# A gated delta rule in f32: whole-head hinted loops, the state product merged with the turning of k, the output projection moved into the next group

## The chip, the cores and the metric

The kernel runs on one core of a Trainium2 chip. The metric is device time in microseconds for one launch that computes all that the reference computes, the lower the better. "Before" is the median of three runs. A profile is one further execution, recorded by the hardware profiler, and all rows below are from it. Engines are TensorE (PE; PEld is its weight load), VectorE (DVE), ScalarE (ACT), GpSimd (POOL) and SyncE (SP), which here only issues DMAs.

## The reference, cut to what matters

The model has two layers. The first layer's attention is a delta rule with eight memory modes, and the change touches nothing else. For each batch (4), head (8) and mode (8) a state S of 64 by 64 goes through 512 tokens; the eight modes' outputs are summed with softmax weights, multiplied by a gate and projected by Wo.

```python
def step(S, inp):
    q_t, k_t, v_t, b_g, b_beta = inp
    S = S * jnp.exp(b_g)[..., None, None]
    kv = jnp.einsum('mbhk,mbhkv->mbhv', k_t, S)
    dv = (v_t[None] - kv) * b_beta[..., None]
    S = S + k_t[..., :, None] * dv[..., None, :]
    o_t = jnp.einsum('mbhk,mbhkv->mbhv', q_t, S)
    return (S, o_t)
...
o = jnp.einsum('tmbhv,hm->bthv', ys, mode_w)
gate = jax.nn.sigmoid((x @ Wg).reshape(B, T, H, DV))
o = o * gate
return o.reshape(B, T, H * DV) @ Wo
```

All is f32. The rest (projections, two feed-forward blocks, a window attention) runs in stages before and after, each behind its own barrier.

## The kernel before, in words

**Tiling.** The work of the delta rule is 32 groups, one for each head and batch entry (head outside, batch inside). A group is 512 tokens in eight chunks of 64 (C), and one chunk is one step: 256 steps. All eight modes are worked on at once. They lie as four units (U) on two halves of the 128 partitions, so each matrix product is eight products of 64 by 64, one for each unit and half; the program's helper for it is `quads` (L907 to L912). In the profile an f32 product leaves two records, so such a run is sixteen MATMUL records.

**One step.** Within a chunk the recurrence is solved with the inverse of a 64 by 64 unit triangular matrix for each mode. Its diagonal blocks of 16 are inverted by substitution on VectorE, for a whole group ahead of time; the blocks between are filled by a Horner scheme. For step n TensorE computes, in this order:

- `back_ks`: k times the state (into the bank su_p), not in a group's first step. VectorE makes r = v - decay * that from it (`back_r`, L1187 to L1194).
- `turn_qt`: the first product of the inverse of step n+1; VectorE masks it (qt).
- `early_gram`: products of k with k and q for step n+15, 128 columns wide; VectorE multiplies with decays (ma).
- `back_w`: the inverse times r (in the first step times v). ScalarE makes u (`back_u`, scaled by the mode's weight), VectorE u2 (`back_u2`).
- `horner` (s1), the first Horner product of the inverse of n+1. VectorE adds.
- `turn_k`: k of step n+1 turned, by products with an identity into the bank kt_p (L951 to L957). ScalarE copies it into one of two buffers kt (L1050).
- `back_q`: the state times q, into the bank of outputs o_p. `back_s`: turned k times u2, the state's update, not in the last step; VectorE adds the decayed state (`back_st`).
- `horner` (s2), the second Horner product; VectorE adds.
- `back_o`: u times the attention part of ma, which ends the step's outputs.
- `decays`: six products that make the arguments of the decays of step n+16; I call the first of them (L988) the mask products. ScalarE takes exponentials.
- `horner` (s3), the third; VectorE adds, and the inverse of n+1 is done (`inv`).
- in the group's last step `back_y`: the gated outputs og times Wo. VectorE makes og ahead of the last addition of the inverse (L1278), then multiplies y with the modulation (L1284) and adds it to x (L1287).

GpSimd rotates k and q for step n+16 (L1132, L1141), decays q (L1153) and the state (L1161), and makes masks (L1146).

**Data from memory.** SP works through a list of DMAs for each group (`follow`), each behind its waits: the eight image writes of ma and the load back of that image as mblk (`bounce_m`, L821, L823), from which VectorE substitutes in the third to sixth step (L1234, L1238); loads of k and q, tables and decays for three groups ahead, in two parts; v; the write of the inverted blocks (`bounce_d`, L831) and twelve loads of them into dd (L752); the gate; and Wo (L808), which waits for y. ScalarE issues four more loads of dd, ahead of its own work in the seventh step (`fetch_d`). Table loads (L775) come only for a new head.

**Order.** The order on every engine is written out by hand, and semaphores join the engines. A wait for a semaphore stands in an engine's queue, so all that follows on that engine waits too. The loop body is sixteen steps on TensorE and GpSimd (two groups); on VectorE and ScalarE it is sixteen steps in a loop of two passes inside a loop over heads; on SP four groups.

## Time and profile before

| what | value |
|---|---|
| median of three runs | 3386.48 us (3373.28 to 3389.03) |
| the profiled execution | 3408.66 us |
| its span, first to last instruction | 3406.8 us |
| TensorE busy in the span | 2627.9 us (77%) |
| TensorE's weight loads | 2244.5 us (66%) |
| VectorE busy | 1808.2 us (53%) |
| GpSimd busy | 1624.6 us (48%) |
| ScalarE busy | 1098.5 us (32%) |
| granted TensorE clock, mean of the span | 0.915 |

The clock is a share of full speed, and in any stretch it is one of two levels, 1.2 and 2.4 GHz. An engine's busy time is the union of its instructions; a row of the timeline merges equal instructions that follow each other, and the bracket at its end is the idle time of that engine before it, with what ended it. "issue" there means that the engine waited for nothing that the profile shows. Matmul records overlap, so the time that a run takes is read from the start of one run to the start of the next, not from its length. A window is a stretch of the span, for which each engine's busy time is summed.

### The profile page before, as it was taken

The numbers are of one execution on the slowest core, as the hardware profiler recorded it, in microseconds if no ns is written. First come the engines' busy times: TensorE is split into PE (matmuls) and PEld (weight loads), VectorE is DVE, ScalarE is ACT, GpSimd is POOL, SyncE is SP. The second block draws the span as 40 slices with busy tenths as digits, with TensorE's granted clock in tenths as the row PEclk, the third lists the DMA queues.
The fourth block names the chain that finished last, engine by engine and source line by source line (L and its number), as shares of the span: only waits on it lengthen the run. The fifth ranks groups of instructions, "written<-read, shape, count | busy, mean of one in ns | idle before, by whom it ended". The sixth has DMA issues, their size and how long they took to land. (4 is left out here: it accounts for less than half of the span.)

```text
span 3406.8 us, 130602 instructions
## 1 busy us (share of the span) xinstructions
PE 2627.9 (77%) x50267; PEld 2244.5 (66%) x50267; DVE 1808.2 (53%) x4523; ACT 1098.5 (32%) x3772; POOL 1624.6 (48%) x1718
## 2 busy tenths in 40 slices
PE   4824888888888888888888888888822279879997
PEld 3303778877877777787787787788711158855554
DVE  5632556555555655565565565556566646633333
ACT  2732333333333332333333333333312136522221
POOL 0208666666666666666666666666600025500000
PEclk7967999999999999999999999999956589979999
DMA  1373332332232233233333323231200000000000
GB/s 46 148 206 78 52 72 49 55 80 49 55 75 55 49 66 65 50 68 64 57 61 65 59 50 75 53 54 31 39 7 0 0 14 0 0 20 19 18 18 12
DMA packets 565676, 173.55 MB, mean 51 GB/s; under 512 B 479392, under 2 KB 540480, under 8 KB 564544
## 3 DMA queue, kind: packets, MB, share of 16 engines
q1 hardware_dynamic: 495360, 160.76, 21.7%
q10 hardware_dynamic: 69696, 4.33, 1.4%
q8 instruction: 412, 6.75, 0.9%
q14 instruction: 208, 1.70, 0.2%
HBM read 107.83 MB, written 57.15 MB: 48 GB/s over the span
## 5 line engine op out<-in xcount | busy, mean ns | idle before, releaser
L1132 POOL TENSOR_TENSOR t<-qk,tab 128x512 f32<-128x512 f32 x544 | 680.2, 1272 | 8.5 <-DMA qk<-qk_d 8.5
L1068 ACT ACTIVATE dk<-bank,lnb 128x64 f32<-128x64 f32 x1088 | 253.3, 315 | 540.4 <-PE bank L992 526.2
L1050 ACT ACTIVATE kt<-bank 128x256 f32<-128x256 f32 x257 | 98.9, 385 | 953.3 <-PE bank L956 793.2
L1141 POOL TENSOR_TENSOR kq<-t 128x512 f32<-128x512 f32 x272 | 344.6, 1267 | 90.2 <-POOL t L1132 45.3
L911 PE MATMUL bank<-s,qt 64*64 64x64 f32 x8224 | 360.9, 222 | 14.7 <-DVE s L1213 11.8
L911 PEld LDWEIGHTS bank<-s,qt 64*64 64x64 f32 x8224 | 330.4, 139 | 36.7 <-issue 21.4
L932 PE MATMUL bank<-kq 64*64 64x128 f32 x4336 | 314.3, 283 | 33.6 <-POOL kq L1141 20.6
L1204 DVE TENSOR_TENSOR ma<-bank,dk 128x512 f32<-128x512 f32 x271 | 187.3, 691 | 203.2 <-PE bank L932 170.7
L1146 POOL TENSOR_TENSOR gm<-const,logdec 128x256 f32<-128x256 f32 x272 | 167.0, 614 | 264.0 <-PE bank L992 261.8
L1153 POOL TENSOR_TENSOR qg<-kq,dq 128x256 f32<-128x256 f32 x271 | 197.5, 729 | 190.3 <-issue 189.6
L932 PEld LDWEIGHTS bank<-kq 64*64 64x64 f32 x4336 | 259.9, 142 | 41.0 <-issue 41.0
L911 PE MATMUL bank<-dd,ma 64*64 64x64 f32 x4112 | 188.5, 229 | 107.2 <-issue 60.7
L1213 DVE TENSOR_TENSOR inv<-bank,dd 128x256 f32<-128x256 f32 x257 | 108.3, 422 | 285.7 <-PE bank L911 285.7
L969 PE MATMUL bank<-ma,u 64*64 64x64 f32 x4096 | 191.5, 228 | 84.6 <-ACT u L1058 69.5
L911 PEld LDWEIGHTS bank<-dd,ma 64*64 64x64 f32 x4112 | 158.0, 139 | 137.1 <-issue 128.0
L1213 DVE TENSOR_TENSOR s<-bank,dd 128x256 f32<-128x256 f32 x514 | 216.3, 421 | 51.7 <-PE bank L911 48.8
L1058 ACT ACTIVATE u<-bank,modew 128x64 f32<-128x64 f32 x1024 | 236.8, 320 | 9.8 <-DVE u L1209 8.2
L911 PE MATMUL bank<-u,kt 64*64 64x64 f32 x3584 | 166.3, 221 | 94.2 <-issue 81.5
L969 PEld LDWEIGHTS bank<-ma,u 64*64 64x64 f32 x4096 | 159.6, 139 | 109.9 <-issue 96.6
L2188 DVE SCALAR_TENSOR_TENSOR moe_act_moe<-bank,moe_b1c,moe_sg_moe 128x512 f32<-128x512 f32 x128 | 95.5, 750 | 214.5 <-ACT moe_sg_moe L2052 214.5
L911 PEld LDWEIGHTS bank<-u,kt 64*64 64x64 f32 x3584 | 139.2, 136 | 103.5 <-issue 103.4
L1161 POOL TENSOR_TENSOR sg<-state,gam 128x256 f32<-128x256 f32 x192 | 117.9, 614 | 168.4 <-DVE state L1221 103.1
(348 smaller groups left out, 5804.7 us busy)
## 6 DMA issues: line engine op xcount, KB each, us to landing
d_img<-xblk SPq DMA_DIRECT2D x33, 512.0 KB, 2.6
tab<-tab_d SPq DMA_DIRECT2D x128, 128.0 KB, 3.1
qk<-qk_d SPq DMA_DIRECT2D x128, 128.0 KB, 2.8
qk<-qk_d SPq DMA_DIRECT2D x256, 64.0 KB, 2.4
dd<-d_img SPq DMA_DIRECT2D x396, 32.0 KB, 2.7
tab_d<-proj_tab SPq DMA_DIRECT2D x32, 384.0 KB, 6.4
m_img<-ma SPq DMA_DIRECT2D x264, 32.0 KB, 2.4
mblk<-m_img SPq DMA_DIRECT2D x33, 256.0 KB, 3.1
```

The lines of the kernel that those rows point to most:

```text
L911: last = mm(out[rows, i * C:(i + 1) * C], lhsT[rows, i, :], rhs[rows, i, :], start=start, stop=stop)
L932: last = mm(gram_p[rows, i * P:(i + 1) * P], kq[rows, slot, i, :], kq[rows, slot:q + 1:q - slot, i, :], start=True, stop=True)
L969: last = mm(o_p[rows, c * C:(c + 1) * C], u[rows, i, :], ma[rows, slot, i, 1, :], start=(c == 0 and i == 0), stop=(i == U - 1))
L1058: last = A(u[:, i, :], w_p[:, i * C:(i + 1) * C], ACT.Copy, scale=s.modew[:, bass.ds(head, 1), i:i + 1].rearrange("p o u -> p (o u)"))
L1068: last = A(dk[:, i, :], arg_p[:, i * C:(i + 1) * C], ACT.Exp, bias=s.lnb[:, bass.ds(e, 1), i:i + 1].rearrange("p o u -> p (o u)"))
L1132: last = TTT(dst[:, :, :, :], qk[:, :, part, t].unsqueeze(2).broadcast_to([P, 2, U, C]), tab[:, part, :, t].unsqueeze(1).broadcast_to([P, ...
L1141: TTT(kq[:, slot:q + 1:q - slot, :, :], t1[:, :, :, :], t2[:, :, :, :], ALU.add).then_inc(rotd, 1)
L1146: TTT(gm[:, :, :], per_unit(s.c("upto")), scalars(s.logdec, e), ALU.mult).then_inc(gmd, 1)
L1153: TTT(qg[:, slot, :, :], kq[:, RING + slot % 2, :, :], dq[:, :, :], ALU.mult).then_inc(qgd, 1)
L1161: TTT(sg[:, :, :], st[c % 2][:, :, :], scalars(s.gam, n), ALU.mult).then_inc(sgd, 1)
L1204: TTT(ma[:, slot, :, :, :], gram_p[:, :].rearrange("p (u w c) -> p u w c", u=U, w=2), dk[:, :, :].unsqueeze(2).broadcast_to([P, U, 2, C]), ...
L1213: TTT(out[:, :, :], units(inv_p), dd[:, slot % CB, :, 0, :], ALU.add).then_inc(done, 1)
```

## The change

The diff, cut to what the prediction speaks of:

```diff
-        kt = [sb(f"kt{i}", [P, U, C]) for i in range(2)]
-        st = [sb(f"state{i}", [P, U, DV]) for i in range(2)]
+        kt = sb("kt", [P, U, C])
+        st_eye = [sb(f"state{i}", [P, U, 2, DV]) for i in range(2)]
+        st = [t[:, :, 0, :] for t in st_eye]
...
+        def hinted(eng, end):
+            return nc.Fori(0, end, engines=[eng.engine], hint_back_edge=True)
...
-                    hold(ogd, g + 1)
+                    hold(ogd, g + 2)
                     load_gate(vh_h, vh_i)
-                    hold(yp, g + 1)
+                    hold(yp, g + 2)
                     load_wo(vh_h)
...
-            with sp.Fori(0, H - 1) as h:
+            with hinted(sp, H - 1) as h:
...
-            def back_ks(g, c, slot):
-                stood(std, g * (CB - 1) + c)
-                quads(su_p, kq[:, slot, :, :], st[c % 2]).then_inc(ksp, 1)
+            def back_ks(n, g, c, slot):
+                pe.wait_ge(ktd, n)
+                if c > 0:
+                    stood(std, g * (CB - 1) + c)
+                else:
+                    stood(kgd, g * (CB - 1))
+                for i in range(U):
+                    for rows in halves:
+                        if c == 0:
+                            last = mm(ks_p[rows, i, 1, :], kq[rows, slot, i, :], s.c("eye2")[rows, :], start=True, stop=True)
+                        else:
+                            last = mm(ks_p[rows, i, :, :].rearrange("p w c -> p (w c)"), kq[rows, slot, i, :],
+                                      st_eye[c % 2][rows, i, :, :].rearrange("p w c -> p (w c)"), start=True, stop=True)
+                last.then_inc(ksp, 1)
...
-                if back and c > 0:
-                    back_ks(g, c, slot)
+                if back:
+                    back_ks(n, g, c, slot)
...
                 if back:
                     back_w(n, g, c)
+                if back and c == 0:
+                    back_y(g - 1)
                 if horners:
                     horner(qtd, h, dd[:, hslot % CB, :, 0, :], s1p)
-                    turn_k(h, hslot)
...
                 if horners:
                     horner(s1d, h, s1, s2p)
-                if back:
-                    back_o(n, c, slot)
                 decays(e + 1, g + 2, c)
                 if horners:
                     horner(s2d, h, s2, s3p)
-                if back and c == CB - 1:
-                    back_y(g)
+                if back:
+                    back_o(n, c, slot)
...
-            with pe.Fori(0, H * B // 2) as gg:
-                for par in range(2):
+            with hinted(pe, H) as head:
+                for i in range(B):
                     for c in range(CB):
-                        iteration(gg * 2 + par, par, c, True)
+                        iteration(head * B + i, i % 2, c, True)
+            back_y(H * B - 1)
...
-            def k_turned(h, par):
-                act.wait_ge(ktp, h + 1)
-                A(kt[par][:, :, :], units(kt_p), ACT.Copy).then_inc(ktd, 1)
+            def k_turned(n, g, c):
+                act.wait_ge(ksp, n + 1)
+                if c > 0:
+                    act.wait_ge(kgd, g * (CB - 1) + c)
+                A(kt[:, :, :], ks_p[:, :, 1, :], ACT.Copy).then_inc(ktd, 1)
...
+                if back and c == 0:
+                    add_y(g - 1, (bi - 1) % B)
                 if back and c < CB - 1:
                     back_u2(n)
```

The same loop form, one hinted loop over eight heads with a body of four groups, takes the place of the loops on TensorE, ScalarE, GpSimd and VectorE, and SP's gets the hint. The state's buffers hold an identity beside each unit's state, written once; one product of k with the pair gives k times the state and turned k, in one bank (ks_p, which was kt_p). There is one kt instead of two. The y product of a group and VectorE's two operations of it (now `add_y`) are made in the first step of the next group, the last one behind the loop.

On TensorE, in an inner step, from behind the first Horner product to the state product, the rows of the program are, before (kt is turned k, hide and identb the mask products, ma with u the output product):

```order
L956 MATMUL bank<-const,kq 64x64 x8
L963 MATMUL bank<-qg,state 64x64 x8
L142 REGISTER_ALU
L911 MATMUL bank<-u,kt 64x64 x8
L911 MATMUL bank<-s,qt 64x64 x8
L969 MATMUL bank<-ma,u 64x64 x8
L142 REGISTER_ALU
L988 MATMUL bank<-hide,identb 64x256 x2
L990 MATMUL bank<-gm,const 64x256 x2
L992 MATMUL bank<-qlog,pick 64x256 x2
L911 MATMUL bank<-s,qt 64x64 x8
L911 MATMUL bank<-state,kq 64x64 x8
```

and now:

```order
L972 MATMUL bank<-qg,state 64x64 x8
L142 REGISTER_ALU
L916 MATMUL bank<-u,kt 64x64 x8
L916 MATMUL bank<-s,qt 64x64 x8
L142 REGISTER_ALU
L997 MATMUL bank<-hide,identb 64x256 x2
L999 MATMUL bank<-gm,const 64x256 x2
L1001 MATMUL bank<-qlog,pick 64x256 x2
L916 MATMUL bank<-s,qt 64x64 x8
L978 MATMUL bank<-ma,u 64x64 x8
L931 MATMUL bank<-state,kq 64x128 x8
L916 MATMUL bank<-dd,ma 64x64 x8
```

The run with the identity (const,kq) is gone, the state product is 128 columns wide, and the output product (ma,u) stands behind the third Horner product (the second of the two s,qt) instead of ahead of the mask products.

On VectorE, from the second Horner addition of a group's last step into the next group's first step, the rows are, before (og is the gated output, modr the modulation, x the sum; in brackets the semaphores that are waited for):

```order
L1213 TENSOR_TENSOR s<-bank,dd 128x256 [waits s2_mm]
L1278 TENSOR_TENSOR og<-bank,gate 128x512 [waits gate_in,y_mm,o_mm]
L1213 TENSOR_TENSOR inv<-bank,dd 128x256 [waits s3_mm]
L1284 ISA [waits y_mm]
L1284 TENSOR_TENSOR bank<-bank,modr 128x512
L1287 ISA [waits y_done]
L1287 TENSOR_TENSOR x<-x,bank 128x512
L1197 ISA
L1198 TENSOR_TENSOR qt<-bank,const 128x256 [waits qt_mm]
L1202 REGISTER_ALU [waits o_mm]
L1204 TENSOR_TENSOR ma<-bank,dk 128x512 [waits gram_mm,decays]
```

and now:

```order
L1220 TENSOR_TENSOR s<-bank,dd 128x256 [waits s2_mm]
L1298 TENSOR_TENSOR og<-bank,gate 128x512 [waits gate_in,o_mm]
L1220 TENSOR_TENSOR inv<-bank,dd 128x256 [waits s3_mm]
L1204 ISA
L1205 TENSOR_TENSOR qt<-bank,const 128x256 [waits qt_mm]
L1209 REGISTER_ALU [waits o_mm]
L1211 TENSOR_TENSOR ma<-bank,dk 128x512 [waits gram_mm,decays]
L1262 TENSOR_TENSOR bank<-bank,modr 128x512 [waits y_mm]
L1265 TENSOR_TENSOR x<-x,bank 128x512 [waits y_done]
L1215 REGISTER_ALU
L1216 ISA [waits w_mm]
L1216 TENSOR_TENSOR u<-bank,ud 128x256
```

The multiplication and the addition for y have moved from ahead of the masked qt to behind ma, directly ahead of u2 (the last row). The gated output stands where it stood, ahead of the inverse; the output product that it waits for comes later on TensorE.

## Rows read from the trace of the kernel before

**Rows 1.** Windows, the delta rule's whole loop: us, each engine's busy time, clock, DMA.
```profile
356.06:2470.02 2113.96, 1787.88 (x45671) 1676.63 (x45668) 1204.85 (x3222) 668.38 (x2646) 1407.80 (x1468) 0.97 0.30 58
```

**Rows 2.** Windows, sums: stretch one, groups leaving 1 or 3, then 2, then 0.
```profile
sum 331.59, PE 290.94 PEld 270.40 DVE 174.42 ACT 110.38 POOL 239.07; mean PE 19.40 PEld 18.03 DVE 11.63 ACT 7.36 POOL 15.94
...
sum 227.11, PE 180.93 PEld 167.84 DVE 95.07 ACT 63.66 POOL 127.35; mean PE 22.62 PEld 20.98 DVE 11.88 ACT 7.96 POOL 15.92
...
sum 179.73, PE 143.30 PEld 133.50 DVE 82.87 ACT 46.37 POOL 100.80; mean PE 20.47 PEld 19.07 DVE 11.84 ACT 6.62 POOL 14.40
```

**Rows 3.** Windows, sums: stretch two, 15 even groups, then 15 odd.
```profile
sum 340.81, PE 313.98 PEld 299.25 DVE 270.68 ACT 115.50 POOL 262.93; mean PE 20.93 PEld 19.95 DVE 18.05 ACT 7.70 POOL 17.53
...
sum 372.41, PE 318.14 PEld 303.47 DVE 271.61 ACT 111.72 POOL 256.47; mean PE 21.21 PEld 20.23 DVE 18.11 ACT 7.45 POOL 17.10
```

**Rows 4.** Windows, sums: stretch three even, odd; stretch four, all 30.
```profile
sum 169.82, PE 117.71 PEld 109.15 DVE 70.74 ACT 52.69 POOL 94.43; mean PE 7.85 PEld 7.28 DVE 4.72 ACT 3.51 POOL 6.30
...
sum 142.06, PE 113.43 PEld 105.09 DVE 70.52 ACT 56.09 POOL 91.56; mean PE 7.56 PEld 7.01 DVE 4.70 ACT 3.74 POOL 6.10
...
sum 231.05, PE 206.79 PEld 191.29 DVE 98.64 ACT 72.60 POOL 151.85; mean PE 6.89 PEld 6.38 DVE 3.29 ACT 2.42 POOL 5.06
```

**Rows 5.** Timeline, SP's queue and VectorE: start, us, engine, line, out<-in, idle before.
```profile
1490.38 2.08 SPq L808 DMA_DIRECT2D wo<-in_L_attn_Wo  x2
1500.44 0.34 SPq L823 DMA_DIRECT2D mblk<-m_img  x1
...
1503.98 0.19 DVE L1234 TENSOR_TENSOR prod<-bank,mblk 128x30 f32<-128x30 f32 x1 [2.54 <-DMA mblk<-m_img]
```

**Rows 6.** Timeline, TensorE, a step without long waits.
```profile
1441.83 0.63 PE L911 MATMUL bank<-s,qt 64*64 64x64 f32 x16
...
1442.46 0.68 PE L969 MATMUL bank<-ma,u 64*64 64x64 f32 x16
1442.94 0.30 PE L988 MATMUL bank<-hide,identb 64*64 64x256 bf16 x2
...
1443.59 0.66 PE L911 MATMUL bank<-s,qt 64*64 64x64 f32 x16
1444.06 0.66 PE L911 MATMUL bank<-state,kq 64*64 64x64 f32 x16
1444.89 0.70 PE L911 MATMUL bank<-dd,ma 64*64 64x64 f32 x15 [0.17 <-issue]
```

**Rows 7.** Timeline, ScalarE and TensorE, a seventh step, even group.
```profile
1472.10 0.38 ACT L1050 ACTIVATE kt<-bank 128x256 f32<-128x256 f32 x1 [4.73 <-issue]
...
1473.45 0.68 PE L969 MATMUL bank<-ma,u 64*64 64x64 f32 x16 [1.73 <-ACT u L1058]
```

**Rows 8.** Windows, sums: group-end steps with back edge (15), without (16).
```profile
sum 192.17, PE 130.88 PEld 120.72 DVE 77.00 ACT 37.71 POOL 82.81; mean PE 8.73 PEld 8.05 DVE 5.13 ACT 2.51 POOL 5.52
...
sum 124.91, PE 110.91 PEld 101.22 DVE 72.67 ACT 38.67 POOL 81.52; mean PE 6.93 PEld 6.33 DVE 4.54 ACT 2.42 POOL 5.09
```

**Rows 9.** Timeline, TensorE, across a back edge.
```profile
1415.65 1.16 PE L1000 MATMUL bank<-wo,og 128*128 128x128 f32 x8
1419.55 0.68 PE L911 MATMUL bank<-dd,ma 64*64 64x64 f32 x16 [2.74 <-issue]
1420.03 1.07 PE L932 MATMUL bank<-kq 64*64 64x128 f32 x16
1420.91 0.66 PE L911 MATMUL bank<-vh,inv 64*64 64x64 f32 x16
```

**Rows 10.** Timeline, VectorE, end of a group.
```profile
1484.46 0.69 DVE L1287 TENSOR_TENSOR x<-x,bank 128x512 f32 x1 [0.16 <-DVE bank L1284]
```

**Rows 11.** Timeline, TensorE, a gap inside a run of sixteen.
```profile
1503.84 0.39 PE L911 MATMUL bank<-u,kt 64*64 64x64 f32 x7 [1.77 <-issue]
```

**Rows 12.** Waits, TensorE: who waited for whom, us, times, longest.
```profile
PE bank L911 <- issue: 160.8, 162, 3.2
```

**Rows 13.** Page, queues: packets, MB, share of 16 engines.
```profile
q8 instruction: 412, 6.75, 0.9%
```

82 lines of the change are left out of this document (37 added, 45 removed).

## The prediction

> **What bounds the kernel now.** I read the page first, then windows, because the page's averages mix stages. The loop of the delta rule, from the first mask product (L988) of its first step to that of its last, takes 2113.96 us: 255 steps of 8.29 us, in which TensorE is busy 1787.88 us, VectorE 1204.85 and GpSimd 1407.80 [rows 1]. No engine fills it, so something is waited for. To find what, I cut every group of eight steps at four events and summed the stretches over groups 1 to 30 of 32.
>
> Stretch one runs from the mask products of the eighth step of the group before to the first substitution product (L1234), in the group's own third step. Its sums are those of the 15 groups whose number leaves 1 or 3 when divided by 4 (22.1 us each), of the 8 that leave 2 (28.4) and of the 7 that leave 0 (25.7) [rows 2]; a round of four has a mean of 24.6. Stretch two goes on to the group's last substitution operation, in the sixth step: 22.7 us in the 15 even groups, 24.8 in the 15 odd ones [rows 3]. Stretch three goes to the mask products of the seventh step, 11.3 us even and 9.5 odd, and stretch four to those of the eighth, 231.05 / 30 = 7.7 [rows 4]. Together 66.5 us a group; 32 of them make the loop.
>
> Then I looked in each stretch for what ends last. In stretch one it is SP's list. SP comes to the output weights at 1490.38, some nine us into the stretch, has the image's load out at 1500.44, and VectorE, idle for 2.54 us, gets its first product at 1503.98 [rows 5]. That is an odd group, with TensorE already waiting for nothing of its own; groups that leave 2 have eight table loads of a new head ahead of the same list. Stretch two is TensorE's steps. In it a step loses twice to VectorE and ScalarE: from the state product (1444.06) to the next product (1444.89) are 0.83 us where a run of sixteen takes 0.47 (1443.59 to 1444.06), the rest being the wait for the inverse, and from the second Horner product (1441.83) to the output product (1442.46) are 0.63 [rows 6]. Stretch three is a chain of copies in even groups: ScalarE stands until the image lands and it has issued four DMAs (4.73 us idle), copies the turned k, scales u, and TensorE's output product waits 1.73 us for u [rows 7].
>
> **The change, part by part.** *Loops.* TensorE's body grows from 16 steps to 32, so 15 back edges become 7, hinted. A boundary step with a back edge takes 192.17 / 15 = 12.8 us, one without 124.91 / 16 = 7.8 [rows 8]: 5.0 us, of which 2.74 are TensorE's own gap behind the y product [rows 9]. But 8 of the 15 open groups that leave 2, where SP's list ends at 28.4 anyway: nothing there. The 7 others open groups that leave 0, and remain, with a hint; SP's back edge is there as well. Bounds: nothing, or down to the list's 22.1. I take 23.7 for 25.7, nearer the list, if a hint on all five engines does what its name says.
>
> *One product of 128 columns for two of 64.* A run of sixteen records (an f32 product leaves two) of 64 columns takes 0.47 us [rows 6], one of 128 columns 0.88 (1420.03 to 1420.91) [rows 9]. So 0.94 becomes 0.88: 0.06 us less in seven steps of eight. The Trainium skill (TensorE: Matmul & The Clock Gate, section Back-to-back issue gap) has about 60 cycles for anything up to 64 columns and 134 for 128; by that the merged product would cost 0.09 us more, and the change would lose 21 us over 224 steps where I count 13 won. The rows say 29 and 55 ns a record, and decide. The copy of turned k (0.38 us [rows 7]) now follows the state product of its own step and VectorE's kg, instead of coming a step early. TensorE has three runs (0.47, 0.88, 0.47) before the state update can want it, and that update waits for u2 behind the third of them: covered, except where ScalarE is held, in the seventh step.
>
> *The output product behind the third Horner product.* Its 0.47 us now cover the inverse's addition, and u has two runs more: 0.36 and 0.16 us a step go. Given back: the third Horner product has only the mask set (0.65, from 1442.94 to 1443.59) between it and the second, which I put at 0.1, and the state update stands a run closer to u2, 0.05. Net 0.35 a step; bounds 0 and 0.52. GpSimd's 1407.80 / 255 = 5.5 us a step, with its waits, lies below the 6.4 that this leaves.
>
> *The y product in the next group's first step.* VectorE's two operations of it, 0.69 us each with 0.16 between [rows 10], leave the group's end and come ahead of u2, behind y (1.16 us [rows 9]). The gate's operation (as large, 0.69) now waits for an output product that comes last, ahead of the inverse. I expect TensorE to wait 0.85 us for the inverse and 1.7 for u2 in the first step. These waits lie in stretch one. TensorE's path through it is 21 runs of 0.47, five of 0.88, three mask sets of 0.65, y at 0.9, these waits and 0.8 for VectorE's steps at its end, 20.5 us together; 1.3 of code loads make 21.8, against the list's 22.1: as long as each other, so the later of the two makes 22.6. SP now waits for y in the first step before the output weights; y is done some six us into the stretch, and SP comes there after nine, so the list isn't held. Cover gone, each us would count 24 times.
>
> *Code.* A gap of 1.77 us stands inside a run of sixteen equal products that wait for nothing [rows 11]; I read it as TensorE waiting for its program. Line 911 has 162 such waits, 160.8 us [rows 12]; without the 15 back edges' 2.74 these are 120 us, 0.3 for each of the 412 loads of program that the busiest queue of that kind made [rows 13]. The new loop has 8% fewer TensorE instructions a step (346 for 375, counted in the program), and they fall in other places. Bounds: 8% of 120, 10 us, gained or, if all stood where this one stands, far more lost. I take 0.6 a group gained in stretch two: the odd groups, where such gaps stand, are 2.1 us longer there than the even ones, and I let about half of that, over both kinds, be spread to where it is covered.
>
> **The sum**, per group. Stretch one: (0.5 + 0 + 0.5 - 2.0) / 4 = -0.25. Stretch two: three steps by 0.35 and 0.06, and 0.6: -1.85. Stretch three: from the copy's start to the output product are 1.35 us now (1472.10 to 1473.45 [rows 7]) and a run more to the mask products, 1.82; it would be 0.38, a hand-over of 0.1 and two runs, 1.42; so -0.4, and -0.5 in odd groups: -0.45. Stretch four: -0.35, -0.06 and -0.1 of code: -0.5. Together -3.05 us, by 32 groups -98. The profiled execution took 3408.66 us, 22 more than the median of the three runs, 3386.48; 98 less is 3311 for it and **3288** for the median.
>
> **Rivals.** (a) *The hints do nothing.* Then groups that leave 0 keep 25.7 and the heavier first step, 26.2 for 23.7: 8 by 2.5 is 20 us, 3308. For it: nothing in these rows shows a hint. Against: nothing either; it is what the diff asks for.
>
> (b) *The first step becomes the bound.* If TensorE's path there is 1.5 us longer than I added up, stretch one takes 24.1 and 25.2 us: 24 groups by 1.5 is 36 us, 3324; with 3 us, 3360. For it: the two waits are estimates, and VectorE's queue is served in order. Against: the list has hidden such things so far.
>
> (c) *Code loads land where TensorE has just been let go; slower.* Place: the loop's loads, 8% fewer than 412, some 380. Price: now about 0.3 us each, as worked out above; up to the 1.77 of [rows 11]. At 0.56 the gain is used up (380 by 0.26 is 99); at 0.8 they cost 190 us more than now, and the kernel takes 92 us more: 3478. For it: with fewer other waits there is less for a load to hide behind. Against: places are as good as drawn by lot, and there are fewer. The Trainium skill (Runtime: NRT & Kernel Launch, section Instruction fetch mechanics) calls the crossing of a 16 KiB block mostly hidden; by that this rival would cost nothing, and the 19 us above (0.6 a group) would not be won. The row shows a gap where nothing else can be waited for, so here the trace speaks against it.
>
> (d) *All of it comes through.* Steps of 6.35 us with 0.6 of loads make stretch two 19.7 (-4.1), three -1.2, four -1.0, one -0.6: 6.9 by 32 is 220 us, 3166. For it: GpSimd would allow it. Against: stretches one and three are chains of DMAs.
>
> **How the numbers follow.** Forecast 0.42, (a) 0.12, (b) 0.20, (c) 0.12, (d) 0.14. The range reaches from the slower half of (d), 3200, to 3390, which takes in (a), (b) and the beginning of (c); (c)'s rest and (d)'s better half are left out. A measurement of this kernel tells about 0.5% (17 us) from no change. Slower by more is (c) but for its beginning, 0.10; within is that and (b)'s far end, 0.07; faster 0.83.
>
> **What would show it.** Right: steps without a load of 6.3 to 6.5 us; stretch one unchanged at 22 and 28 us with VectorE idle for the image; output products that no longer wait for u; in the seventh step the state update waiting for the copy. Wrong: VectorE's y operations, not the image, ending stretch one; TensorE's gaps inside runs longer than 1 us more often; GpSimd without idle time at a step over 6.5 us.

## The result, and the profile after

The changed kernel takes **3363.6 us** (median of seven runs, 3355.85 to 3371.07); the kernel before takes 3386.17 in seven runs. The ratio is 0.9934, 95% interval 0.9916 to 0.9953: 22.6 us less, where the forecast was 98 less. The sign was right and the size wrong by 75 us.

The profiled execution of the changed kernel took 3365.89 us, near its median. These are the windows that answer to [rows 1 to 4]: first the whole loop, then the sums of stretch one (groups leaving 1 or 3, leaving 2, leaving 0), stretch two (even, odd), stretch three (even, odd) and stretch four, with the mask products now on L997.

```profile
358.50:2426.95 2068.45, 1746.22 (x42088) 1600.43 (x42085) 1205.00 (x3223) 687.23 (x2647) 1401.07 (x1467) 0.97 0.31 59
...
sum 337.29, PE 294.12 PEld 268.06 DVE 184.18 ACT 111.24 POOL 240.81; mean PE 19.61 PEld 17.87 DVE 12.28 ACT 7.42 POOL 16.05
...
sum 203.28, PE 168.76 PEld 152.37 DVE 98.90 ACT 66.22 POOL 131.08; mean PE 21.10 PEld 19.05 DVE 12.36 ACT 8.28 POOL 16.39
...
sum 179.27, PE 142.99 PEld 131.89 DVE 84.91 ACT 50.46 POOL 108.70; mean PE 20.43 PEld 18.84 DVE 12.13 ACT 7.21 POOL 15.53
...
sum 365.09, PE 313.40 PEld 289.43 DVE 272.54 ACT 117.42 POOL 261.01; mean PE 20.89 PEld 19.30 DVE 18.17 ACT 7.83 POOL 17.40
...
sum 346.21, PE 315.77 PEld 288.17 DVE 268.80 ACT 122.97 POOL 266.71; mean PE 21.05 PEld 19.21 DVE 17.92 ACT 8.20 POOL 17.78
...
sum 167.21, PE 106.21 PEld 96.70 DVE 63.88 ACT 50.82 POOL 86.76; mean PE 7.08 PEld 6.45 DVE 4.26 ACT 3.39 POOL 5.78
...
sum 139.90, PE 98.81 PEld 91.11 DVE 62.21 ACT 51.11 POOL 84.59; mean PE 6.59 PEld 6.07 DVE 4.15 ACT 3.41 POOL 5.64
...
sum 216.45, PE 206.19 PEld 190.83 DVE 98.98 ACT 76.32 POOL 140.09; mean PE 6.87 PEld 6.36 DVE 3.30 ACT 2.54 POOL 4.67
```

Divided by the groups, and with a second trace of the kernel before (its run comes last among the experiments):

| us per group | before, [rows 2 to 4] | before, second trace | forecast | after |
|---|---|---|---|---|
| stretch one, leaving 1 or 3 (15) | 22.1 | 21.9 | 22.6 | 22.5 |
| stretch one, leaving 2 (8) | 28.4 | 28.4 | 28.4 | 25.4 |
| stretch one, leaving 0 (7) | 25.7 | 25.4 | 23.7 | 25.6 |
| stretch two, even and odd | 23.8 | 23.4 | 21.9 | 23.7 |
| stretch three, even and odd | 10.4 | 10.1 | 9.9 | 10.2 |
| stretch four | 7.7 | 7.5 | 7.2 | 7.2 |

What TensorE waits for changed hands. These rows group its matrix products by form: busy us and mean ns, then the idle time ahead of them and what ended it. First the kernel before (second trace):

```profile
L911 PE MATMUL bank<-s,qt 64*64 64x64 f32 x8224 | 361.5, 223 | 12.5 <-DVE s L1213 10.9 <-issue 0.4
...
L969 PE MATMUL bank<-ma,u 64*64 64x64 f32 x4096 | 192.3, 228 | 80.2 <-ACT u L1058 69.0 <-issue 10.4
...
L911 PE MATMUL bank<-dd,ma 64*64 64x64 f32 x4112 | 187.2, 228 | 104.0 <-issue 57.6 <-DVE inv L1213 21.7 <-DMA dd<-d_img 7.5
...
L911 PE MATMUL bank<-u,kt 64*64 64x64 f32 x3584 | 166.8, 222 | 88.3 <-issue 72.7 <-DVE u L1209 15.5
```

then the changed kernel:

```profile
L916 PE MATMUL bank<-s,qt 64*64 64x64 f32 x8224 | 362.8, 226 | 42.5 <-DVE s L1220 35.2 <-issue 3.7
...
L931 PE MATMUL bank<-state,kq 64*64 64x128 f32 x3584 | 251.3, 274 | 17.9 <-issue 17.9
...
L916 PE MATMUL bank<-dd,ma 64*64 64x64 f32 x4112 | 180.0, 222 | 57.7 <-issue 29.5 <-DVE inv L1220 19.6 <-DMA dd<-d_img 5.2
...
L916 PE MATMUL bank<-u,kt 64*64 64x64 f32 x3584 | 162.0, 226 | 127.0 <-ACT kt L1061 73.2 <-DVE u L1216 42.5 <-issue 10.8
```

The output product (ma,u) lost its 69 us of waiting for u, as forecast. The state update (u,kt) got 73 us of waiting for the copy of turned k and 27 more for u2. The timeline shows both places, in TensorE's, VectorE's and ScalarE's rows of one group: its first step (from 1519.89), and its seventh (from 1572.86).

```profile
1521.22 0.68 PE L916 MATMUL bank<-dd,ma 64*64 64x64 f32 x16 [0.65 <-DVE inv L1220]
...
1523.17 1.16 PE L1009 MATMUL bank<-wo,og 128*128 128x128 f32 x8
1524.26 0.68 PE L916 MATMUL bank<-dd,qt 64*64 64x64 f32 x16
1526.27 0.68 PE L916 MATMUL bank<-u,kt 64*64 64x64 f32 x16 [1.33 <-DVE u L1216]
...
1524.37 0.70 DVE L1262 TENSOR_TENSOR bank<-bank,modr 128x512 f32<-128x512 f32 x1 [0.79 <-PE bank L1009]
1525.10 0.69 DVE L1265 TENSOR_TENSOR x<-x,bank 128x512 f32<-128x512 f32 x1
1525.71 0.42 DVE L1216 TENSOR_TENSOR u<-bank,ud 128x256 f32<-128x256 f32 x1
...
1573.80 0.79 PE L972 MATMUL bank<-qg,state 64*64 64x64 f32 x16
1578.02 0.77 PE L916 MATMUL bank<-u,kt 64*64 64x64 f32 x16 [3.43 <-ACT kt L1061]
...
1575.25 1.98 ACTq L754 DMA_DIRECT2D dd<-d_img  x4
1577.40 0.38 ACT L1061 ACTIVATE kt<-bank 128x256 f32<-128x256 f32 x1 [6.34 <-issue]
```

In the seventh step ScalarE stands until the image has landed, issues four DMAs, and only then copies k, while TensorE has all else done at 1574.6. The wait costs clock too: in the windows 1571.50 to 1574.50 and 1578.02 to 1581.40 TensorE is busy throughout, and its granted clock is 1.00 in the one and 0.57 in the other, mostly the lower level, behind the wait:

```profile
1571.50:1574.50 3.00, 3.00 (x84) 2.95 (x80) 2.53 (x6) 0.00 (x0) 2.88 (x3) 1.00 0.30 119
1578.02:1581.40 3.38, 3.38 (x54) 3.07 (x56) 0.85 (x2) 0.83 (x5) 0.28 (x1) 0.57 0.46 18
```

A back edge still stops TensorE, hint or not, here ahead of the first step of a group that leaves 0:

```profile
1649.02 0.66 PE L978 MATMUL bank<-ma,u 64*64 64x64 f32 x16
1653.31 0.93 PE L929 MATMUL bank<-const,kq 64*64 64x64 f32 x16 [3.63 <-issue]
```

### The profile page after: what moved, and what is told of

Its sections match the earlier page's. It is cut to its first block and busy times, and to the rows that moved or that the text cites. A ratio compares the mean times of both kernels' runs of the same rounds, so it can differ in the third digit from the quotient of the medians.

```text
span 3363.0 us, 123038 instructions
## 1 busy us (share of the span) xinstructions
PE 2586.1 (77%) x46675; PEld 2167.2 (64%) x46675; DVE 1810.3 (54%) x4527; ACT 1116.9 (33%) x3771; POOL 1619.3 (48%) x1718
## 5 line engine op out<-in xcount | busy, mean ns | idle before, releaser
L916 PEld LDWEIGHTS bank<-s,qt 64*64 64x64 f32 x8224 | 314.1, 140 | 132.3 <-issue 131.3
L916 PE MATMUL bank<-s,qt 64*64 64x64 f32 x8224 | 362.8, 226 | 42.5 <-DVE s L1220 35.2
L931 PE MATMUL bank<-state,kq 64*64 64x128 f32 x3584 | 251.3, 274 | 17.9 <-issue 17.9
L916 PE MATMUL bank<-dd,ma 64*64 64x64 f32 x4112 | 180.0, 222 | 57.7 <-issue 29.5
L931 PEld LDWEIGHTS bank<-state,kq 64*64 64x64 f32 x3584 | 206.5, 137 | 20.9 <-issue 20.9
L1196 DVE TENSOR_TENSOR bank<-bank,gcol 128x256 f32<-128x256 f32 x224 | 96.9, 433 | 208.4 <-PE bank L931 208.4
```

The costliest lines, as they stand in the source:

```text
L916: last = mm(out[rows, i * C:(i + 1) * C], lhsT[rows, i, :], rhs[rows, i, :], start=start, stop=stop)
L931: last = mm(ks_p[rows, i, :, :].rearrange("p w c -> p (w c)"), kq[rows, slot, i, :], st_eye[c % 2][rows, i, :, :].rearrange("p w c -> p (w ...
```

## The experiments

Each ratio is to runs of the kernel before on the same chip; in brackets its 95% interval. 0.001 is 3.4 us, and "against the changed kernel" is the difference to 0.9934; with the two intervals it is good to some 10 us. The slot runs below show that the same code at another place can differ by more, 19 to 46 us, so such a difference is the size of a part only as far as the rows of its waits bear it out. The runs are from several chips and times, beside which the kernel before has medians of 3369.7 to 3386.2 us, so two traces can differ by some 16 us for that alone. My theory: the loops and the inner steps gave what they should or more, and the first and seventh steps took it back. Its rivals: SP's list or the chain of DMAs sets the end anyway; the places of the program's loads, which every edit moves, made the difference.

### Three waits taken away, one at a time

**y_later**: y goes into the state product's bank, free in the first step behind the copy of turned k, so u2 comes first.

```diff
-        y_p = su_p
+        y_p = ks_bank
...
-                if back and c == 0:
-                    add_y(g - 1, (bi - 1) % B)
                 if back and c < CB - 1:
                     back_u2(n)
+                if back and c == 0:
+                    scale_y(g - 1, (bi - 1) % B)
```

> The changed kernel with one thing moved: the y product goes into the bank of the state product (free between the turned k's copy in a group's first step and the state product of its second), so VectorE takes u2 first and scales and adds y behind it; TensorE's state update no longer waits for y's operations. Theory (the first step took back what the loops gave): the wait of 1.33 us for u2 in the first step goes, some 0.2 of it comes back behind the second Horner step, 1.1 us a group. It counts where the image isn't what ends stretch one: in groups that leave 0 and 3 (VectorE comes 2.5 and 1.2 us after the image's landing), 16 groups, 18 us, so about 3346. If nothing but the first step set the pace, 32 by 1.1, 35 us, 3329. Rival (the list of SP ends stretch one in every group): within 8 us of 3364, with VectorE idle for the image in all four kinds of group.

Measured 0.9870 [0.9846, 0.9895], 22 us less than the changed kernel: the theory's 18. The 42.5 us for u2 are gone; in groups leaving 1 and 2 VectorE still begins its substitution 0.02 us behind the image's landing (medians), so there the list held the stretch.

**copy_first**: ScalarE copies k and makes u before it waits for the image.

```diff
-                if (back or g == -1) and c == 6:
-                    fetch_d(g + 1, not back)
                 if back:
                     k_turned(n, g, c)
                     back_u(n, head, g, c)
+                if (back or g == -1) and c == 6:
+                    fetch_d(g + 1, not back)
```

> The changed kernel with ScalarE's work of the seventh step in another order: copy of the turned k, u, and then the wait for the image with its four DMAs (in the changed kernel these stand first). Theory (the copy behind the image costs the seventh step): TensorE's state update of that step stops waiting for the copy (73 us in all in the changed kernel's trace), and the wait goes to the eighth step's first product that needs the four DMAs' data; from the last substitution operation that product starts 15.1, 13.5, 14.2 and 11.2 us now (groups leaving 0, 1, 2, 3) and the data land at 12.2, 11.1, 11.4 and 9.7, so 1.5 to 2.9 us a group are there to gain; where SP's list follows without slack (groups leaving 1) nothing of it counts, so some 5.6 us in four groups, 45 us, 3319. Rival (the chain of DMAs from the image sets the end anyway, and the copy was only what stood at the end of it): within 10 us of 3364.

Measured 0.9811 [0.9790, 0.9833], 42 us less: the theory's 45. The wait went where it was expected, to the first product that needs the DMAs' data (rows of copy_first as above):

```profile
L916 PE MATMUL bank<-dd,ma 64*64 64x64 f32 x4112 | 179.9, 222 | 107.3 <-DMA dd<-d_img 54.3 <-issue 30.4 <-DVE inv L1220 19.2
...
L916 PE MATMUL bank<-u,kt 64*64 64x64 f32 x3584 | 158.2, 222 | 56.5 <-DVE u L1216 42.5 <-issue 13.9
```

It is 54 us there for 73. TensorE's busy time in the loop fell too, from 1746 to 1722 us, the loop's clock going from 0.97 to 0.99.

**list_late**: SP loads the gate and the output weights behind the image of M.

```diff
                 bounce_m(g + 1, par)
+                hold(ogd, g + 1)
+                load_gate(h, i)
+                hold(yp, g + 1)
+                load_wo(h)
```

> The changed kernel with four of SP's loads moved: the gate's two and the output weights' two are issued behind the image of M, for the group itself, not ahead of it for the next group (the first group's output weights are loaded twice). They take 2.9 us of the list. Theory (in groups that leave 1 and 2 SP's list ends stretch one): stretch one of groups leaving 2 falls from 25.4 to about 22.5, where VectorE's own work ends it, those leaving 1 from 22.5 to 22.0, the others stay: 8 by 2.9 and 8 by 0.4, 26 us, 3338. Rival (the list has the time, TensorE's first steps end stretch one): within 8 us of 3364, and stretch one as before the move.

Measured 0.9850 [0.9828, 0.9871], 28 us less: the theory's 26 in sum, though only 2.1 of the 2.9 us stood in stretch one of the groups leaving 2 (25.4 to 23.3); the rest came in the other stretches.

### The hint

**nohint**: `hint_back_edge=False`, nothing else.

> The changed kernel with its loops as they are, of 32 steps, and no hint on any of the five. Theory (a hint does nothing here that shows): the boundary step with the back edge stays at 13.4 us, TensorE's gap behind the output product at 3.6 us, and the time within 8 us of 3364. Rival (the hint spares part of it): that step takes 9.4 and the 5.0 us that a back edge took before, 14.4, 7 us in all; or, if it spares all of the load of the loop's first code, more.

Measured 0.9950 [0.9931, 0.9969], 5 us more, within what can be told. TensorE's gap at the back edge is 3.68 us for 3.57 (means of seven), its boundary step 14.0 for 13.5 (medians). The hint left TensorE's back edge as it was.

### The parts of the change, alone and undone

**loops_alone** and **merged_alone** are the kernel before with one part of the change.

```diff
-            with pe.Fori(0, H * B // 2) as gg:
-                for par in range(2):
+            with hinted(pe, H) as head:
+                for i in range(B):
```

> The kernel before with the loops alone changed: bodies of 32 steps, 7 back edges for 15, hinted on all five engines. Forecast as put (groups that leave 2 end stretch one with SP's list at 28.4 us, back edge or not; those that leave 0 gain up to 2 us by the hint): 0 to 16 us, 0.995 to 1.000 of the kernel before. Rival (each of the eight back edges that go takes its 5.0 us along, and the list of those groups comes earlier with them): 24 to 40 us, 0.988 to 0.993.

Measured 0.9881 [0.9844, 0.9918]: 40 us less, the rival's range, not the forecast's. Stretch one of groups leaving 2 is this sum over its 8 groups in loops_alone, 25.1 us each for 28.4:

```profile
sum 200.71, PE 171.50 PEld 156.21 DVE 94.05 ACT 68.83 POOL 128.85; mean PE 21.44 PEld 19.53 DVE 11.76 ACT 8.60 POOL 16.11
```

In groups leaving 0 it is 24.5 us, for 25.7 and 25.4 in the two traces of before. The list is not independent of the back edge: its issues that took over 0.2 us more than is usual for their line lost 4.2 us a group there before (3.7 in the second trace) and lose 2.7 without it, and the first image write starts 14.6 us into the stretch for 17.0 (16.6).

The second part is the merged product with its copy, in loops of 16 steps and with the output product and y as before:

```diff
-                if back and c > 0:
-                    back_ks(g, c, slot)
+                if back:
+                    back_ks(n, g, c, slot)
...
-                    turn_k(h, hslot)
```

> The kernel before with the state product and the turned k as one product of 128 columns alone (one copy of turned k, taken in its own step; loops of 16 steps, output product and y where they were). Forecast as put: 13 us less, and the seventh step's state update waits for the copy; 0.995 to 1.005. Rival, from the run with the output product in its old place, whose inner steps were as short as the changed kernel's: the merged product stands where only the state product stood, between the third Horner product and the first use of the inverse, so it takes the inverse's wait (37.5 us in the trace of before) and, with 8% fewer instructions on TensorE, some 20 us of code loads with it: 13, 37 and 20, less some 1.1 us in each seventh step, 35: about 35 us less, 0.987 to 0.992.

Measured 0.9850 [0.9823, 0.9876]: 51 us less, a little past the rival's range and far from the forecast's. The inverse's wait is gone without the output product's move, 4.7 us for 21.7 (rows of merged_alone; those of before stand above):

```profile
L916 PE MATMUL bank<-dd,ma 64*64 64x64 f32 x4112 | 177.7, 222 | 17.0 <-DMA dd<-d_img 6.4 <-DVE inv L1222 4.7 <-issue 4.4
...
L916 PE MATMUL bank<-u,kt 64*64 64x64 f32 x3584 | 161.6, 227 | 28.8 <-ACT kt L1062 16.1 <-DVE u L1218 6.7 <-issue 5.7
```

The copy's wait is only 16 us here, for 73 in the changed kernel: of the 33 writes of the image, 5 took over 3.5 us to land here and 22 there (more on that below, with the place of the code). Against the second trace of before, TensorE is busy for 43 us less in the loop, its waits for VectorE are 33 and those for ScalarE 53 us less, and its "issue" waits 77 us more. So the gain did not come from waits for the program, and a part of it may be the image's earlier landing.

**two_products** takes the 128-column product apart again, as two of 64 columns in the same place.

```diff
-                            last = mm(ks_p[rows, i, :, :].rearrange("p w c -> p (w c)"), kq[rows, slot, i, :],
-                                      st_eye[c % 2][rows, i, :, :].rearrange("p w c -> p (w c)"), start=True, stop=True)
+                            mm(ks_p[rows, i, 0, :], kq[rows, slot, i, :], st_eye[c % 2][rows, i, 0, :], start=True, stop=True)
+                            last = mm(ks_p[rows, i, 1, :], kq[rows, slot, i, :], st_eye[c % 2][rows, i, 1, :], start=True, stop=True)
```

> The changed kernel with the product of 128 columns taken apart again: two of 64 columns each, state and turned k, into the same bank and in the same place. Theory (the rows: a run of sixteen records of 64 columns takes 0.47 us, of 128 columns 0.88): 0.06 us a step more, 224 steps, up to 13 us more than the changed kernel, 0.997 of the kernel before; in the trace the two runs take 0.94 for 0.88. Rival (about 60 cycles for anything up to 64 columns and 134 for 128): 0.09 us a step less, up to 21 us less, 0.987.

Measured 1.0207 [1.0187, 1.0227], 92 us more than the changed kernel: far past both. The product itself does what the rows said, 0.93 us a step for 0.88 (first start to the next product's start, medians). Most of the rest stands in "issue" waits, 211 us in the loop for 146 (gaps of over 0.1 us). I read them as waits for the program, but the number of loads does not set them: it is 396 here for 364 on the busiest queue of that kind, while loops_alone has 396 as well and 135 us of such gaps. Ahead of and inside this product they are 30.4 and 48.4 us for 17.9:

```profile
L932 PE MATMUL bank<-state,kq 64*64 64x64 f32 x3584 | 251.1, 220 | 48.6 <-issue 48.4
L931 PE MATMUL bank<-state,kq 64*64 64x64 f32 x3584 | 247.8, 223 | 30.4 <-issue 30.4
```

**o_early** puts the output product back ahead of the masks in all steps, **o_early_eighth** in the eighth alone.

```diff
+                if back:
+                    back_o(n, c, slot)
                 decays(e + 1, g + 2, c)
                 if horners:
                     horner(s2d, h, s2, s3p)
-                if back:
-                    back_o(n, c, slot)
```

> The changed kernel with the output product back in its old place, behind the second Horner product and ahead of the mask products, in all steps. Theory (its place is what the inner steps gained by): TensorE waits again for u (0.16 us) and for the inverse (0.36) in each inner step, less 0.15 given back: 0.35 us in six steps of a group; in the eighth the gate's operation gets its input sooner, so the first step loses its wait for the inverse, 0.6 us. Net 1.5 us a group, of which groups that wait for SP's list (those leaving 1 and 2) hide the part in stretch one: 30 to 48 us more than the changed kernel, 1.003 to 1.008 of the kernel before. Rival (the inner steps gained by where the code loads now fall, not by this): within 10 us of the changed kernel, 0.990 to 0.997.

> The changed kernel with the output product back ahead of the mask products in the eighth step of a group alone. Theory (there it holds up the gate's operation and by that the inverse): the first step's wait for the inverse goes from 0.63 to about 0.1 us and half a microsecond of lower clock with it; with all steps changed back it was 18 us, and all of it came from this one step: 0.986 to 0.990 of the kernel before. Rival (it came from the six inner steps): the changed kernel's time, 0.991 to 0.996.

Measured 0.9881 [0.9860, 0.9901] and 0.9917 [0.9891, 0.9943]: 18 and 6 us less than the changed kernel. The first lies far below the theory's range, and below the rival's by less than its interval: at this place of the code the old order is not dearer in the inner steps. The second lies in its rival's range, and its interval reaches into the theory's, so it does not tell the two apart. In o_early the inverse's wait does not come back, nor u's:

```profile
L978 PE MATMUL bank<-ma,u 64*64 64x64 f32 x4096 | 183.4, 227 | 20.1 <-issue 17.8 <-ACT u L1071 1.8
L916 PE MATMUL bank<-dd,ma 64*64 64x64 f32 x4112 | 182.6, 224 | 44.3 <-issue 28.7 <-DMA dd<-d_img 6.3 <-DVE inv L1222 5.3
```

**y_at_end** makes y and VectorE's two operations at the group's end again, with the output product ahead of the masks in the eighth step.

```diff
-                if back and c == 0:
-                    back_y(g - 1)
...
+                if back and c == CB - 1:
+                    back_y(g)
```

> The changed kernel with the output product y and VectorE's two operations of it back at the end of their own group, and in the eighth step the output product ahead of the mask products (the gate's operation needs it there). Theory (the first step lost by the move what it gained by fewer back edges): the first step without a back edge falls from 9.35 to about 7.7 us; in groups leaving 0 and 3 that counts, in the others the image ends the stretch: 16 by 1.4, 22 us less than the changed kernel, 0.987. Rival (y had to wait at the group's end for its gate, as it did before, and the move only changed where): within 8 us of the changed kernel, 0.991 to 0.996.

Measured 0.9726 [0.9709, 0.9742], 70 us less than the changed kernel, three times what I expected. The first step without a back edge takes 6.9 to 7.5 us for 9.3 to 9.4 (medians by kind of group). 0.9881 by 0.9850, the loops' and the merged product's parts, is 0.973, as if the output product's place in the inner steps added nothing to them and y, with the eighth step's output product, had taken back all that is missing from the changed kernel's time. But these are four kernels, each with its code in other places.

### Is it the step or the place of the code?

Of those 70 us the waits for u2 and the inverse explain some 48 (42.5 to 12.3 and 19.6 to 1.5), of which 22 come back as waits ahead of the Horner products (35.2 to 57.3). Four runs put TensorE's loop at fixed places of a fetch block, with y in the first step (first) and at the end (end). A fetch block is what one load of program brings, some 16 KB (6.75 MB in 412 loads, [rows 13]), and a slot is an instruction's place in it.

```diff
-            return nc.Fori(0, end, engines=[eng.engine], hint_back_edge=True)
+            return nc.Fori(0, end, engines=[eng.engine], hint_back_edge=True, head_slot={pe.engine: 128})
```

> The changed kernel, with the first instruction of TensorE's loop put at slot 0 of a fetch block; nothing else differs, so the block boundaries lie at other products. Place theory (the 64 us between y in the first step and y at the group's end are mostly where the code loads fall): this kernel and the one at slot 128 differ from each other, or from the changed kernel, by 20 us or more. Step theory (y's place in the step itself costs the 64 us): both within 12 us of the changed kernel, 0.990 to 0.997 of the kernel before.

> As the one before it, with the loop's first instruction at slot 128. Place theory: 20 us or more away from the changed kernel or from slot 0. Step theory: 0.990 to 0.997 of the kernel before.

> The changed kernel with y back at the group's end (and the eighth step's output product ahead of the masks), the first instruction of TensorE's loop at slot 0. Step theory: 0.969 to 0.978 of the kernel before, and the same at slot 128. Place theory: the mean over the two slots lies less than 35 us below the mean of the changed kernel at the same slots, and the two differ by 20 us or more.

> As the one before it, at slot 128. Step theory: 0.969 to 0.978. Place theory: 20 us or more away from slot 0 or from the run without a fixed slot (0.9726).

| place | y in the first step | y at the end | difference |
|---|---|---|---|
| as it falls | 0.9934 | 0.9726 | 0.0208 |
| slot 0 | 0.9952 [0.9936, 0.9969] | 0.9772 [0.9748, 0.9795] | 0.0180 |
| slot 128 | 0.9896 [0.9874, 0.9918] | 0.9863 [0.9839, 0.9887] | 0.0033 |

Neither theory alone holds. y in the first step was the slower at all three places, by 47 us in the mean; but the same instructions differ by 19 and by 46 us between places, and the difference is 11 us at one of them. So y's move (with the eighth step's output product) costs something between 11 and 70, and part of the 70 belongs to the place of the code.

The stretches tell more. In one and four together, where y, VectorE's operations of it and the eighth step's output product stand, the traces with y in the first step are longer by 7 us (as it falls), 4 (slot 0) and 10 (slot 128), summed over groups 1 to 30. In two and three, where none of these instructions stands, they are longer by 56 and 54 us and shorter by 7. What holds at all three places is small; whether the rest is an after-effect of the first step or the place of the code is not shown.

One way in which a place may act can be read from the traces: the image of the inverted blocks, for which ScalarE stands in the seventh step, lands sooner or later. The page of the profile gives the median time from issue to landing, for slot 0 and then slot 128 with y at the end:

```profile
d_img<-xblk SPq DMA_DIRECT2D x33, 512.0 KB, 2.6
d_img<-xblk SPq DMA_DIRECT2D x33, 512.0 KB, 4.2
```

Most landings fall into two bunches, 2.6 to 3.3 and 4 to 5 us, and what goes with the second is a load of program. In the 20 traces, 244 image writes had a 16 KB load of the busiest instruction queue under way at their issue or beginning in the next 2.1 us; 237 of them took 3.5 us or more, with a median of 4.5. Of 143 with no such load in their first 2.6 us, 8 took that long, and the median is 2.65; of the 273 with a load that began between, 48. Where the loads fall changes with the loop's slot. In end_slot0 and end_slot128 stretch three takes 8.6 us behind a quick landing (37 groups) and 10.7 behind a slow one (23), and 6 groups of the one run and 17 of the other have a slow one: by this estimate, 11 by 2.1, that is some 23 of the 31 us between the two. TensorE's own "issue" gaps do not account for it, 157 us in the faster and 138 in the slower. With y in the first step slot 0 has fewer slow landings (9 of 33 for 21) and is the slower all the same, by its stretches one and two, so this isn't the only way.

### Together

**all_three** joins y_later, copy_first and list_late, with the eighth step's output product ahead of the masks. **best** takes y_at_end, copy_first and list_late; **best_o** has the output product ahead of the masks in all steps besides. Their edits are those above.

> The changed kernel with the three moves together (y in the bank of the state product, behind u2; the turned k's copy and u ahead of ScalarE's wait for the image; the gate's and the output weights' loads behind the image of M), and in the eighth step the output product ahead of the mask products. Singly the three took 21, 42 and 28 us off the changed kernel. Theory (the three bounds stand at different places and each hid the others' rest): at least their sum, 91 us, and up to 20 more for the first step's wait for the inverse: 0.961 to 0.967 of the kernel before, steps of all kinds at 6.4 to 8 us but for those with a back edge or a wait for the image's parts. Rival (one of them, the DMA chain from the image, sets the group's length, and the savings overlap): about 50 us, 0.979.

> The changed kernel with y and its operations back at the group's end (and the eighth step's output product ahead of the masks), the turned k's copy and u ahead of ScalarE's wait for the image, and the gate's and the output weights' loads behind the image of M. Singly these took 70, 42 and 28 us off the changed kernel. Theory (they stand at three different places; the first and the third both shorten stretch one and overlap): 110 to 140 us less than the changed kernel, 0.952 to 0.962 of the kernel before. Rival (as with the three moves tried before, the sum of some 110 us gave 75: the code loads of the new places take back a third): 0.962 to 0.970.

> The kernel with the three moves (y at the group's end, the copy ahead of the image, the loads behind the image of M: 0.9636 of the kernel before), with the output product back behind the second Horner product in all steps. Theory (its place in the inner steps gives nothing, the merged product covers the inverse's wait either way): 0.957 to 0.970, the spread that the places of the code alone make. Rival (the forecast's reading, 0.35 us in each of six inner steps): 0.976 or more.

Measured 0.9710 [0.9693, 0.9728], 0.9636 [0.9608, 0.9663] and **0.9523 [0.9503, 0.9542]**: 76, 101 and 139 us less than the changed kernel. The first two stay behind the sums of their parts (91 and 140). best_o, median 3219.77 us, is the fastest kernel of all, 158 us below the kernel before on its chip (3377.99); it lies below the range that I had expected. Its waits beside those of best:

```profile
L915 PE MATMUL bank<-s,qt 64*64 64x64 f32 x8224 | 353.8, 220 | 45.8 <-issue 30.2 <-DVE s L1220 9.2
...
L915 PE MATMUL bank<-dd,ma 64*64 64x64 f32 x4112 | 179.4, 223 | 52.7 <-DMA dd<-d_img 27.6 <-issue 18.0 <-DVE inv L1220 3.3
L915 PE MATMUL bank<-u,kt 64*64 64x64 f32 x3584 | 157.3, 223 | 19.3 <-DVE u L1216 11.2 <-issue 7.8
```

In best the first two wait 28.9 us for VectorE's sum and 47.4 for the image's parts. So with the output product ahead of the masks the kernel is 38 us faster here, as it was 18 in o_early. Either could be the place of the code alone. But for the forecast's gain of some 58 us by the later place to hold, the places would have to make up 76 and 96 us.

### The kernel before, once more

**before_again** is the kernel before, unchanged.

> The kernel before, unchanged, for a second trace of it. The first trace's execution took 22 us more than the median of its runs. Theory (an execution's own spread, in transfers and code loads, not in TensorE's work): TensorE's busy time in the loop within 10 us of the first trace's 1788 us, the loop 2085 to 2115 us for 2114, the difference in waits for code and for the image. Rival (the first trace is the rule): loop within 5 us of 2114, all stretches as in the first trace.

Measured 0.9997 [0.9979, 1.0016]; its loop:

```profile
356.60:2436.19 2079.59, 1779.64 (x45671) 1670.71 (x45667) 1203.08 (x3222) 666.48 (x2646) 1405.87 (x1467) 0.97 0.31 59
```

TensorE's work is the same to 8 us, the loop is 34 us shorter (where the median of the kernel before is 8 us lower), a little under the 2085 that I had as its lower end. TensorE's "issue" gaps of over 0.1 us sum to 158 us for 184.

## Why the prediction was wrong

The step that failed is stretch two of the sum, "three steps by 0.35 and 0.06, and 0.6: -1.85" us a group: the runs showed -0.1, some 57 of the 75 us that are missing. The other terms missed as well, some of them upwards.

**What bounds it** stood in part: in groups leaving 1 and 2 the image still ends stretch one. In groups leaving 3 and 0 VectorE now begins its substitution 1.2 and 2.5 us behind the landing (0.02 and 1.6 before), the first of the signs of being wrong that the prediction names. The two traces of before differ by 34 us of loop, more than the change gave; but the forecast was a difference, so the miss lies in its terms.

**Stretch two, -1.85**: it stayed (23.8 to 23.7; 23.4 in the second trace), and TensorE's busy time in it too, 21.1 and 21.0 us a group. The waits for VectorE went from some 1.2 to 0.6 us a group, but TensorE's "issue" gaps in it went from 1.7 to 2.3: even groups have 2.8 for 0.7, and odd groups 1.7 for 2.7. "0.6 a group gained" had the sign wrong for this stretch, though over the whole loop such gaps fell, from 184 and 158 to 146 us. The shortest steps did come down as forecast (6.2 to 6.4 us for 6.7 to 7.0, second to fourth step), but the medians of the three steps of this stretch stayed (7.3 to 7.6 us for 7.4 to 7.5 in the second trace). Rival (c)'s mechanism is there, not its price. The Trainium skill (Runtime: NRT & Kernel Launch, section Instruction fetch mechanics) calls the crossing of a 16 KiB block mostly hidden. If "issue" gaps are waits for the program, this trace does not agree: without the seven back edges' 3.57 us they are some 120 us in the changed kernel's loop.

**The output product behind the third Horner product** (0.35 us in four steps and 0.4 in stretch three, some 58 us) and **the merged product** (at most 13 us): merged_alone is 51 us faster than the kernel before, and the output product's place gave nothing in the two pairs that differ by it (o_early and best_o, beside the changed kernel and best). The waits that I credited to the one were taken by the other: the merged run is 0.88 long where the state product was 0.47, and it stands between the third Horner product and the first use of the inverse. Nearly right in sum, wrong in cause. The 0.1 us given back at the third Horner product was mis-sized in the sixth step: from the mask products to it are 0.65 us in nearly all steps before, now 0.8 in most, and 1.5 in the sixth, behind VectorE's last substitutions (medians).

The price of 64 columns against 128 was right (0.057 us a step in two_products). The Trainium skill's figures (TensorE: Matmul & The Clock Gate, section Back-to-back issue gap: about 60 cycles for up to 64 columns, 134 for 128) would, as an estimate, have two_products 0.09 us a step faster. This trace does not agree.

**The loops** (0.5 of a group's sum, 16 us): 40 alone, nearly all of it in stretch one. The step "8 of the 15 open groups that leave 2, where SP's list ends at 28.4 anyway: nothing there" failed: the list itself came 3.3 us earlier. Of "I take 23.7 for 25.7" nothing is left in the changed kernel, 25.6. But groups leaving 0 have 24.5 us in loops_alone and 23.5 in y_at_end, so by these runs the loops gave one to two us there and y's place took them back. Rival (a) was right that the hint does nothing that shows, and not that these groups then gain nothing.

**The copy, "covered, except where ScalarE is held, in the seventh step"**: the exception was named and not priced. I counted stretch three at -0.45 from the output product's side. The state update stands two runs ahead of the output product, so the same chain from the image now stops TensorE earlier in the step. Stretch three fell by 0.2. In copy_first it is 7.6 us a group for 10.2, and stretch four, where the wait went, 8.3 for 7.2.

**y in the first step**: the waits were 0.65 and 1.33 us where I put 0.85 and 1.7, and odd groups' stretch one is 22.5 for 22.6. What failed is "as long as each other, so the later of the two": groups leaving 0, with VectorE 2.5 us behind the image, pay in full (25.6 us for 23.5 in y_at_end), and the loss of clock and of the later stretches was in no term. In stretches one and four together the move cost 4 to 10 us, near the 8 that I counted; in the whole loop 11 to 70, with an open share of the code's place. The first step at 9.3 us for 7.8 is rival (b)'s mechanism. That its 3360 us lies 4 us from the measured time is luck, as stretch two, of which it says nothing, made up most of the miss.

**What stays open**: why the "issue" gaps of stretch two moved into the even groups, which places of the code are good (11 or 70 us for y), and why an image write takes longer with a load of program beside it. That "issue" gaps are waits for the program is a reading; no run varied the loads alone.

## What to carry to other kernels

Run each part of a change alone before crediting it: here two parts gave 91 us singly and the whole 23, and one part got another's credit. When an operation is moved into a step, ask which engine's queue it now stands in front of, and price the step in which that engine is held by something else. In code that does not stay loaded, no difference under some 50 us should be believed from one place of the code; the parts' own sizes above (18 to 51 us) are about that or under, and stand only with the rows of waits that moved with them.

## What the runs showed that I had not expected

- The same instructions, with TensorE's loop at another place of a fetch block: 46 us apart (y_at_end and end_slot128), 31 between slots 0 and 128.
- 224 runs of eight products of 128 columns split in two: 13 us of product time, 92 us of time, at one place of the code.
- Two executions of one program differ by 34 us in the loop, 26 of them in TensorE's "issue" gaps.
- The image's write, with the same bytes, mostly lands after 2.6 to 3.3 us when no 16 KB load of program falls on it, and after 4 to 5 us when one does early on.
